# Six step sequences merged by another common order, with cross-tile waits written out

## The diff under test

All lists still have the same 625 steps, and the order within each of the six sequences is kept; only the way in which they are merged differs. The tables are now four, one for TensorE and the DMA queue and one for each of VectorE, ScalarE and GpSimd, but the four strings have the same digits, so that all engines still follow one common order. Up to the 45th step nothing moves. The largest moves between there and the end: `h0` 0 and 1 of tile 0 stand about five places earlier; around tile 1's first feed-forward layer norm, `k1` and `v1` of tile 0 go ahead of the last expert products, `ln_stats 2` of tile 1 stands between `s0 14` and `s0 15` and ahead of `acc0 13` instead of behind it, `ln_apply 2` ahead of `acc0 14`, and `h0` 1 and 2 of tile 1 ahead of its `gate` and of tile 0's `ln_apply 3` and `T 3`; near the end of that stage `k1` of tile 1 and `ln_stats 4`, `ln_apply 4` of tile 0 come a few places earlier, and `aT` of tile 0 goes 14 places later. Explicit waits are added for buffers that one tile leaves to the other.

```diff
--- before.py
+++ after.py
@@ -197,21 +197,51 @@
            + [of(t, second_experts(t)) for t in range(TILES)] + [of(1, [("w21s", p) for p in range(SUBS)])])
 
 
-MERGE = ("000000000000000000000000000000000000001000100011101101100101110110011122222111111011222212121122"
-         "221112221211221222222222212222112222222212221222212222222211222201220202101031011301333333300333"
-         "333030303330033333300003033030330033303303333303333033330333333330303313033301301414044441446014"
-         "444064014644446441144444441144444444044444441444414444144444411444444144414411144444441444144144"
-         "414444444444444444441444144444444444444444414444441144414444444141444115155545155545145555555555"
-         "555555555555555555555555555555555555555555555555555555555555555555555555555555545555555555545555"
-         "5555555555555555555555555555555555555555555555555")
-
-
-def woven():
+MERGE = ("000000000000000000000000000000000000001000100110110110100101110102120211112221011211112221121122"
+         "121212221222122122221222122222211222222212222212222221222210022101222122210333301131013033333003"
+         "330330303330033003300333030333330003333300333033333333033330333330013103303333301440144641446410"
+         "444640414444044461414441441444444404444144441444414444441444444441144444444441444141444444111114"
+         "444444444444444444444444141444444444444444441444441444144144441441441114514545555545555551555555"
+         "555555555555555555555555555555555555555555555555555555555555555555555555555555555555555555555455"
+         "5545555555555555555555555555555555555555555555555")
+
+
+MERGE_VECTOR = (
...
+
+
+MERGE_SCALAR = (
...
+
+
+MERGE_GPSIMD = (
...
+
+
+def woven(merge):
     left = [iter(stream) for stream in STREAMS]
-    return [next(left[int(digit)]) for digit in MERGE]
-
-
-SCHEDULE = woven()
+    return [next(left[int(digit)]) for digit in merge]
+
+
+SCHEDULE = woven(MERGE)
+VECTOR_ORDER = woven(MERGE_VECTOR)
+SCALAR_ORDER = woven(MERGE_SCALAR)
+GPSIMD_ORDER = woven(MERGE_GPSIMD)
 
 
 TURNS = [s for s in first_experts() if s[0] in ("h0", "y0")]
@@ -842,7 +872,7 @@
             act.wait_ge(first_set, 1)
             act.activation(first_exp[:, :], first_exp[:, :], ACT.Exp)
 
-            for name, j, t in SCHEDULE:
+            for name, j, t in SCALAR_ORDER:
                 banks = banks_of(name, j, t)
                 b = banks[0] if banks else None
                 if name == "combine" and j == 0:
@@ -858,11 +888,16 @@
                                    ACT.Copy).then_inc(prep_a, 1)
                 elif name == "ctx_split":
                     act.wait_ge(ctx_loaded[t], 16)
+                    if t:
+                        wait_full(act, banks_of("k0", H0 - 1)[0], "k0", H0 - 1, 0)
                     act.activation(op_hi[:, :], ctx_t[t][:, :], ACT.Copy).then_inc(ctx_hi_done[t], 1)
                 elif name == "k0":
+                    if t and j == 0:
+                        wait_full(act, 1, "S0", SUBS - 1, 0)
                     copy_out(b, kp[:, j, :], name, j, t)
                 elif name == "k1":
 
+                    wait_full(act, 1, "S1" if t else "S0", SUBS - 1, 1 - t)
                     wait_full(act, 0, name, j, t)
                     act.wait_ge(banding, 2)
                     for i in range(HB):
@@ -898,7 +933,8 @@
                                              bias=mx0[t][:, j, h:h + 1], accum_out=sm0[t][:, j, h:h + 1])
                     ins.then_inc(free[j % 2], 1)
                 elif name == "exp1":
-
+                    if j == 0:
+                        wait_full(act, 3, "PT1" if t else "PT0", SUBS - 1, 1 - t)
                     act.wait_ge(max_done[t], SUBS + 2 * j + 1)
                     for h in range(HB):
                         cols = slice(SEQ * h, SEQ * h + SEQ)
@@ -911,6 +947,8 @@
                 elif name == "PT0":
                     copy_out(b, pt0[:, j, :], name, j, t)
                 elif name == "PT1":
+                    if j == 0:
+                        wait_full(act, 4, "PV1" if t else "PV0", SUBS - 1, 1 - t)
                     for half in banks:
                         copy_out(half, pt[:, j % 2, TILE * (half - 2):TILE * (half - 1)], name, j, t)
                 elif name == "route_b":
@@ -999,7 +1039,7 @@
                 dve.wait_ge(banding, 1)
                 dve.tensor_tensor(band[:, :], bands[:, 0:HB], bands[:, HB:H1], ALU.add).then_inc(banding, 1)
 
-            for name, j, t in SCHEDULE:
+            for name, j, t in VECTOR_ORDER:
                 banks = banks_of(name, j, t)
                 b = banks[0] if banks else None
                 if name == "combine" and j == 0:
@@ -1010,6 +1050,8 @@
                                                  scalar=DH0 ** -0.5, in1=A_hi[:, heads, :].bitcast(F32), op0=ALU.mult,
                                                  op1=ALU.subtract).then_inc(prep_v, 1)
                 elif name == "v0":
+                    if t and j == 0:
+                        wait_full(dve, 4, "PV0", SUBS - 1, 0)
                     wait_full(dve, b, name, j, t)
                     dve.tensor_copy(vp[:, j, :], BANK[b]).then_inc(free[b], 1)
                 elif name == "ln_stats":
@@ -1041,6 +1083,8 @@
                     if j == 2:
 
                         dve.wait_ge(rstd_ready[t], j)
+                        if t:
+                            wait_full(dve, 4, "T", 2, 0)
                         layer_norm(tz, src, 1, t).then_inc(z_ready[t], 1)
                     dve.wait_ge(rstd_ready[t], j)
                     if j == 3:
@@ -1058,6 +1102,8 @@
                 elif name == "exp0":
                     row_max(j % 2, "S0", j, t)
                 elif name == "exp1":
+                    if j == 0:
+                        wait_full(dve, 3, "PT1" if t else "PT0", SUBS - 1, 1 - t)
                     for half in range(2):
                         row_max(half, "S1", j, t)
                     dve.wait_ge(max_done[t], SUBS + 2 * j + 2)
@@ -1249,7 +1295,7 @@
             pool.affine_select(out=ident[:, :], in_=ident[:, :], compare_op=ALU.not_equal, fill=1.0, base=0,
                                pattern=[[-1, P]], channel_multiplier=1).then_inc(consts, 1)
 
-            for name, j, t in SCHEDULE:
+            for name, j, t in GPSIMD_ORDER:
                 if name == "ln_stats":
 
                     pool.wait_ge(var_ready[t], j)
```

More of the change, by code:

```diff
@@ new lines @@
+MERGE_VECTOR = ("000000000000000000000000000000000000001000100110110110100101110102120211112221011211112221121122"
+         "121212221222122122221222122222211222222212222212222221222210022101222122210333301131013033333003"
+         "330330303330033003300333030333330003333300333033333333033330333330013103303333301440144641446410"
+         "444640414444044461414441441444444404444144441444414444441444444441144444444441444141444444111114"
+         "444444444444444444444444141444444444444444441444441444144144441441441114514545555545555551555555"
+         "555555555555555555555555555555555555555555555555555555555555555555555555555555555555555555555455"
+         "5545555555555555555555555555555555555555555555555")
@@ new lines @@
+MERGE_SCALAR = ("000000000000000000000000000000000000001000100110110110100101110102120211112221011211112221121122"
+         "121212221222122122221222122222211222222212222212222221222210022101222122210333301131013033333003"
+         "330330303330033003300333030333330003333300333033333333033330333330013103303333301440144641446410"
+         "444640414444044461414441441444444404444144441444414444441444444441144444444441444141444444111114"
+         "444444444444444444444444141444444444444444441444441444144144441441441114514545555545555551555555"
+         "555555555555555555555555555555555555555555555555555555555555555555555555555555555555555555555455"
+         "5545555555555555555555555555555555555555555555555")
@@ new lines @@
+MERGE_GPSIMD = ("000000000000000000000000000000000000001000100110110110100101110102120211112221011211112221121122"
+         "121212221222122122221222122222211222222212222212222221222210022101222122210333301131013033333003"
+         "330330303330033003300333030333330003333300333033333333033330333330013103303333301440144641446410"
+         "444640414444044461414441441444444404444144441444414444441444444441144444444441444141444444111114"
+         "444444444444444444444444141444444444444444441444441444144144441441441114514545555545555551555555"
+         "555555555555555555555555555555555555555555555555555555555555555555555555555555555555555555555455"
+         "5545555555555555555555555555555555555555555555555")
```

## The program it belongs to

```python
x = x + L0_xattn(layernorm(x), ctx)    # 8 heads of 64; q from x, k and v from ctx (64 tokens a sequence)
x = x + L0_ffn(layernorm(x))           # 16 experts, top 4: y = clipped swiglu(t @ w1.T + b1) @ w2.T + b2
x = x + L1_xattn(layernorm(x), ctx)    # 16 heads of 8
x = x + L1_ffn(layernorm(x))           # 8 experts of width 512, top 2: y = silu(x @ W1) @ W2
# both ffn sum r[:, e] * y_e over all experts; r is zero where the expert was not chosen
# x: (128, 64, 128) f32, ctx: (128, 64, 128) f32
```

## Baseline

| | |
|---|---|
| median of three runs | 287.36 us (286.45 to 289.2) |
| span of the profiled execution, slowest core | 284.7 us (cores 282.5 to 284.7) |
| TensorE products (PE) busy | 263.8 us, 93% |
| VectorE (DVE) busy | 213.9 us, 75% |
| ScalarE (ACT) busy | 203.1 us, 71% |
| GpSimd (POOL) busy | 149.3 us, 52% |
| share of the chain that ended last | PE 74%, DVE 13%, issue 6%, ACT 5% |
| granted TensorE clock | 1.00 in nearly all stretches |

### One profiled run, no edit

One profiled execution on the slowest core, in us unless ns is written; L12 is line 12 of the kernel. 1 busy time (PEld: TensorE's weight loads), 2 busy tenths in 40 slices (PEclk: granted clock), 3 DMA queues, 4 the chain that ended last, 5 costly groups with the idle time before them and its releaser, 6 DMA issues.

```text
span 284.7 us, 6362 instructions; the slowest of 8 cores (282.5 to 284.7 us)
## 1 busy us (share of the span) xinstructions
PE 263.8 (93%) x1773; PEld 193.1 (68%) x1773; DVE 213.9 (75%) x555; ACT 203.1 (71%) x478; POOL 149.3 (52%) x123
## 2 busy tenths in 40 slices
PE   7998798999999977779999799899999899999995
PEld 3742374655788755557988587577877587876775
DVE  0626685787886979999979798798756876588785
ACT  2576949999866755888667868879867349876760
POOL 2135036696576544533256268463577509998850
PEclk9999999999999999999999999999999999999999
DMA  6999500000000000000000000020111000801001
GB/s 148 276 295 329 205 0 2 0 5 0 1 2 0 5 0 0 3 0 2 2 1 1 2 0 3 0 79 37 39 26 16 1 0 5 242 15 41 0 0 37
DMA packets 3984, 12.97 MB, mean 46 GB/s; under 512 B 464, under 2 KB 864, under 8 KB 3440
## 3 DMA queue, kind: packets, MB, share of 16 engines
q1 hardware_dynamic: 3952, 12.59, 14.8%
HBM read 12.03 MB, written 0.56 MB: 44 GB/s over the span
## 4 chain that ended last, share of the span: by engine, by line
PE 74%; DVE 13%; issue 6%; ACT 5%; POOL 1%; DVEq 0%; ACTq 0%; POOLq 0%
PE ps L563 9%; PE ps L717 8%; PE ps L564 8%; PE ps L567 8%; PE ps L620 4%; PE ps L816 4%; PE ps L831 4%; PE ps L819 4%; PE ps L817 4%; PE ps L767 3%; PE ps L667 3%; PE ps L756 2%; PE ps L649 2%; DVE x_at L1171 2%; PE ps L572 2%
## 5 line engine op out<-in xcount | busy, mean ns | idle before, releaser
L1292 POOL TENSOR_TENSOR work<-work 128x512 f32<-128x512 f32 x32 | 40.8, 1277 | 38.7 <-ACT work L934 38.7
L948 ACT ACTIVATE work<-ps 128x512 f32<-128x512 f32 x64 | 38.4, 600 | 15.7 <-PE ps L567 14.1
L1171 DVE SCALAR_TENSOR_TENSOR x_at<-ps,r,x_at 128x128 f32<-128x128 f32 x128 | 35.9, 343 | 6.0 <-PE ps L717 5.1
L717 PEld LDWEIGHTS ps<-w,work 128*128 128x128 f32 x256 | 32.0, 191 | 6.7 <-issue 5.4
L717 PE MATMUL ps<-w,work 128*128 128x128 f32 x256 | 35.2, 280 | 0.6 <-POOL work L1292 0.6
L931 ACT ACTIVATE work<-work 128x512 f32<-128x512 f32 x32 | 20.3, 634 | 20.5 <-DVE work L1158 20.5
L491 POOL TENSOR_TENSOR s_lo<-work,s_hi 128x512 fp32r<-128x512 f32 x16 | 21.0, 1314 | 16.1 <-ACT s_hi L953 11.3
L953 ACT ACTIVATE s_hi<-work 128x512 fp32r<-128x512 f32 x33 | 21.0, 638 | 11.0 <-DVE work L1181 5.6
L1181 DVE SCALAR_TENSOR_TENSOR work<-work,ps 128x512 f32<-128x512 f32 x32 | 21.3, 681 | 8.7 <-ACT work L948 8.6
L1189 DVE SCALAR_TENSOR_TENSOR work<-work,ps 128x512 f32<-128x512 f32 x32 | 21.7, 682 | 6.1 <-ACT work L948 3.4
L1257 POOL TENSOR_TENSOR rs<-vv,minus_half 128x4 f32<-128x4 f32 (+1 forms) x8 | 9.7, 1216 | 31.5 <-DVE vv L1034 30.1
(11 more groups left out here) (203 smaller groups left out, 677.8 us busy)
## 6 DMA issues: line engine op xcount, KB each, us to landing
work<-w SPq DMA_DIRECT2D x1, 2048.0 KB, 18.7
w_sb<-w SPq DMA_DIRECT2D x1, 2048.0 KB, 26.5
kp<-r_rows SPq DMA_DIRECT2D x7, 256.0 KB, 7.2
Cw<-r_rows SPq DMA_DIRECT2D x5, 256.0 KB, 3.4
work<-w10T SPq DMA_DIRECT2D x1, 1024.0 KB, 11.1
w<-w20T SPq DMA_DIRECT2D x1, 1024.0 KB, 21.4
ex<-qk SPq DMA_DIRECT2D x1, 512.0 KB, 5.1
ctx_t<-ctxT SPq DMA_DIRECT2D x2, 256.0 KB, 8.7
```

What stands on the lines that cost most here:

```text
L717: mm = pe.matmul(BANK[b][:, P * s:P * s + P], s0[:, j % 3, P * s:P * s + P], w20[:, j, :], start=True, stop=True, skip_group_check=True)
L948: act.activation(s1t[:, j % 6, :] if t else th1[:, j % 2, :], BANK[b], ACT.Tanh, scale=0.5).then_inc(th1_ready[t], 1)
L1171: ins = dve.scalar_tensor_tensor(out=x_at[t][:, s, :], in0=BANK[yb][:, P * s:P * s + P], scalar=r0[t][:, s, j:j + 1], in1=x_at[t][:, s, :] ...
L1292: pool.tensor_tensor(s0[:, j % 3, :], s0[:, j % 3, :], g0[:, j % 3, :], ALU.mult).then_inc(s0_ready[t], 1)
```

## Expected

TensorE was taken to bound the kernel almost everywhere, except the stretch behind 80 to 100 us, with VectorE nearly full. Gains of 0.9, 1.2, 0.6 and 0.2 us sum to 2.9 us, from 287.4 to 284.5 us, range 281.0 to 289.0.

## Timing with the edit

The kernel now needs 3.1% more time.

The kernel became slower: 296.08 us (295.14 to 296.73) against 286.9 us for the kernel before in the same session, a ratio of 1.0307 with a 95% interval of 1.0255 to 1.0358.

What follows compares the result with a forecast made beforehand.

Steps and rivals of the forecast that it cites:

- VectorE's operations keep their length: Whole kernel: work is neither added nor removed, apart from about 14 waits; no size was given for longer operations.
- the moves outside the middle stretch are worth 0.2 us: Later in the kernel than the stretch behind 80 to 100 us: smaller moves may give 0.2 us.
- the transposes of tile 1's norm come 0.9 us earlier: TensorE's 1.60 us wait for normalized rows: one VectorE sum fewer ahead of the normalization, an estimated gain of 0.9 us.
- The late activation product on GpSimd: Tile 0's last activation behind GpSimd's 1.65 us power: delays that expert's second product, takes back much of the transposes' gain.
- two expert products fill the 1.37 us wait for the copied transposes: TensorE's wait for a transpose copied by ScalarE: two expert products now ahead should fill most of it, 1.2 us.
- half of the last wait of 1.20 us goes, 0.6 us: TensorE's wait for a sum at the end of the stretch behind 80 to 100 us: half taken as gained, 0.6 us.
- the added waits cost nothing: About 14 explicit waits added for things long done, counted as nothing.
- The way to the other side that was named: Stretch with VectorE nearly full: 4.17 us of waits stay, three 1.1 us blocks come on top, 290.7 us; slower by over 1%: 0.18.

## Looking back

### Why the prediction was wrong

The kernel became 3.1% slower where about 1% faster was forecast. The main cause: the new order starts VectorE's small operations within SBUF (the routing's copies and products, the normalizations) while GpSimd works on tensors in SBUF, and they then stand still until GpSimd's operation ends; a copy took 2.02 us instead of 0.17. Shown by this: with GpSimd's eight 2.37 us weight subtractions narrowed to a sixteenth, the new order fell from 1.0307 to 1.012 of the time before, while the old order with the same cut took 1.0018. With four more GpSimd operations of the middle stretch narrowed, the new order took 1.0018 as well. So even with most of these stalls gone the new order is not faster than the old one: the forecast gain was not there.

Point by point:

- **That VectorE's operations keep their length: this step failed, and the sum lacked the term.** Every number of the sum was a duration from the trace of before, or a part of one, moved to another place in the order. But such a duration belongs to its neighbours. The routing's copy of 8 numbers a partition took 0.17 us before and 2.02 us after, beside a 2.37 us GpSimd subtraction that had begun 0.38 us earlier; a product took 2.24 us, a normalization 2.06 instead of 1.12. On the slowest core VectorE's busy time rose by 7.8 us, from 213.9 to 221.7, with the same 555 instructions; with the eight subtractions narrowed it was 214.9. The trace of before already had the sign: one routing product took 1.19 us there, and its twin 0.2; a subtraction that started at 168.59 us ended with the long one. It reads (VectorE and GpSimd, before):

```profile
168.59 2.37 POOL L1280 TENSOR_TENSOR A<-w_sb,w_hi 128x1024 fp32r<-128x1024 f32 x1 [0.31 <-ACT w_hi L963]
...
169.82 1.19 DVE L1133 TENSOR_TENSOR msk<-rep,gl 128x32 f32<-128x32 f32 x1
```

  The Trainium skill, in "SBUF — State Buffer", section "Who interferes with whom", states that VectorE and GpSimd share a pair of SBUF ports, that a VectorE instruction with two SBUF inputs contends with a GpSimd instruction that reads SBUF, that a VectorE instruction in a mode that takes both ports, which a copy or a tensor-scalar can enter, contends with GpSimd, and that the one that issues first has the pair for the whole instruction while the other is blocked. The trace agrees: 175.95 + 2.02 us ends within 0.03 us of 175.57 + 2.37 us. It also agrees on the exception that the page names, a VectorE instruction with at most one SBUF input outside those modes: two of 128x512 with one input in SBUF and one in PSUM took 1.27 us together, 0.68 us being the length of one, while a subtraction ran.

- **That the moves outside the middle stretch are worth 0.2 us: failed.** They were the larger part of the loss in the traces, 2.9 + 2.1 us against 3.9 in the middle. The second routing of tile 0 lost 2.9 us, since three of the four weight subtractions there had moved up by 5 to 8 of 625 places and the routing's steps down by 2 to 6, so that they met; with that stage alone put back the ratio fell to 1.0187. The first routing lost 2.1 us; with it alone put back, 1.0189. Small moves in the list were enough. With the subtractions narrowed and the middle stretch put back, what is left of these moves is worth nothing either: 0.9998.

- **That the transposes of tile 1's norm come 0.9 us earlier: failed in the kernel as changed.** Counted from the last score products of tile 1's first attention, they came 0.4 us later than in the old order (there TensorE was 1.2 us behind the old order, at the transposes 1.6 us). The late activation product on GpSimd was forecast, and TensorE waited 0.77 us for the product behind it; but the normalization, too, took 1.91 us instead of 1.11. With the eight subtractions narrowed the transposes came 0.6 us earlier by the same count. What the forecast had at nothing is the price of the two sums that went behind the normalization: TensorE waits 1.24 us, right behind the transposes, for the first of them to empty a PSUM bank.

- **That two expert products fill the 1.37 us wait for the copied transposes: failed.** This wait stands behind the transposes of tile 0's next norm, and the two products were moved ahead of them. One of the two had stood in the right place before (TensorE, before):

```profile
107.66 0.63 PE L639 MATMUL ps<-ident,z 128*128 128x128 f32 x4
108.05 0.47 PE L563 MATMUL ps<-op_hi,w_lo 128*128 128x512 f32 x1
...
108.59 0.40 PE L567 MATMUL ps<-op_lo,w_hi 128*128 128x512 f32 x1
```

  After the change a second product of an expert stands there (at 116.21 us), and the wait only fell to 0.99 us, with others of 1.24, 1.51 and 2.32 us around it. Between the transposes of tile 1's norm and the ninth expert product TensorE lost 3.9 us. Behind these waits its granted clock fell, on seven of eight cores; on the slowest it was 0.66 over 5 us, a stretch partly at 2.4 and partly at 1.2 GHz. With this stretch alone put back the ratio was 1.011 and the clock stayed at 0.998 or more on all cores; with the subtractions narrowed besides it was 0.9998.

- **That half of the last wait of 1.20 us goes, 0.6 us: failed.** A wait of 0.94 us for such a sum on VectorE was still there, one expert later.

- **That the added waits cost nothing: right.** The old order with all of them took 1.0001 of the time before (0.9953 to 1.0048).

- **The way to the other side that was named,** waits that only shift with VectorE full, ending at 290.7 us, had the right direction and about a third of the size (3.3 us of 9.2), for want of the same term.

What stays open: put back one at a time, the stages give back 4.4% of 3.1%, with intervals too wide to say whether the losses feed on one another. By how much the clock, rather than the waits, adds to the loss was not separated; on cores whose clock stayed at 1.000 the span was 290.4 us with the new order (the others 291.6 to 295.2) and 286.0 and 286.2 with the subtractions narrowed (the others 286.7 to 287.3), which makes it the smaller part, by one execution of each. That the middle stretch's rest is wholly VectorE held beside GpSimd, and not in part GpSimd's results being handed on earlier, rests on one run and on the traces: between 107 and 135 us none of the idle time of TensorE, VectorE or ScalarE after the change is put down to GpSimd.

### What to carry to other kernels

Where VectorE and GpSimd both work within SBUF, an order of steps is also a choice of which operations meet: price a move by what the other engine does at that moment, not by the operation's length in the old trace. After a change of order, compare first the busy time of each engine with the same count of instructions; if it grew, list the groups by shape, and look for operations that end with another engine's. Short operations that stand ahead of what TensorE waits for belong away from GpSimd's long ones. The operation with one input in PSUM was not held here; moving an input there to avoid the stall was not tried. And a product that is to fill a wait has to stand where the wait is, behind the step that is waited for.

### What was not expected of the hardware

A held operation is counted as busy, not idle: the row of the 2.02 us copy shows no wait at all, and so nothing in it names GpSimd. Small operations lose most for their size: a copy of 8 numbers a partition became 12 times as long (2.02 us for 0.17), a product of 32 numbers took 2.24 us beside a 2.37 us subtraction. And narrowing the same eight subtractions gained nothing in the old order of steps (1.0018, though VectorE's busy time fell there too, from 213.9 to 211.1 us) and 1.9% in the new one with the same work, where TensorE waits for what stands behind the held operations.
